# An attention block: joined maxima in a PSUM bank, and the value projection split by GpSimd

### Which function is being tuned?

```python
x_n = _group_norm(x, gn_w, gn_b)          # 32 groups
q = _conv1x1(x_n, wq, bq)                 # 256 -> 256 channels, k and v likewise
q, k, v = (to_heads(q), to_heads(k), to_heads(v))
attn = jnp.einsum('bhqd,bhkd->bhqk', q, k) * hd ** (-0.5)
attn = jax.nn.softmax(attn, axis=-1)
out = jnp.einsum('bhqk,bhkd->bhqd', attn, v)
out = out.transpose(0, 1, 3, 2).reshape(bsz, c, h, wd)
out = _conv1x1(out, wp, bp)
return x + out
```

### What was edited?

Two parts. First, the joined maxima of a unit are reduced into the PSUM bank of its last maximum instead of the SBUF tile `mx4`, the shift is scaled from there, and the semaphore that frees this bank (`s_mx_free`) is raised by the scaling and no longer by the last reduction; VectorE drains after that reduction, and the joining follows it directly in the slot. Second, for a value job ScalarE writes an fp32 copy `e32_v` of the bank and so frees it; GpSimd makes `v_hi` and `v_lo` from the copy, after the weighing that last read the old values, and VectorE has no part in it.

```diff
+        e32_v = sb("e32_v", [P, HALF])
-        mx4 = sb("mx4", [P, 2, 2, QT])
...
-                wait(sp, s_shift, joined(U))
+                wait(sp, s_mx_free, all_full(*(("one", U) if U < SINGLES else ("two", U // 2))))
...
-                if kind in "kq":
+                if kind in "kqv":
                     wait(pe, s_e32[kind], nth(i, j, b) + 1)
-                elif kind == "v":
-                    wait(pe, s_lo[kind], nth(i, j, b) + 1)
...
                 if kind == "v":
-                    nc.scalar.activation(v_rows(v_hi, i, j), bank[:, :].rearrange("p (n d) -> p n d", d=D), ACT.Copy,
-                                         scale=QKV_SCALE / (Z_SCALE * W_SCALE)).then_inc(s_hi["v"], 1)
+                    wait(act, s_lo["v"], nth(i, j, b))
+                    nc.scalar.activation(e32_v[:, :], bank[:, :], ACT.Copy,
+                                         scale=QKV_SCALE / (Z_SCALE * W_SCALE)).then_inc(s_e32["v"], 1)
...
+                if last_of(kind, n, j):
+                    then(last)
+                else:
+                    last.then_inc(s_mx_free, 1)
...
-                wait(dve, s_mx_free, all_full(*(("one", U) if U < SINGLES else ("two", V))))
+                width = len(units_joined(U))
+                wait(dve, s_mx_free, all_full(*(("one", U) if U < SINGLES else ("two", V))) - 1)
                 for h in units_joined(U):
                     wait(dve, s_shift_dma[h], 16 * (V - 1))
-                then(nc.vector.reduce_max(mx4[:, V % 2, heads, :], mx8[:, V % 2, heads, :, :], AX.X))
-                nc.vector.tensor_scalar(shift[:, V % 2, heads, :], mx4[:, V % 2, heads, :], -1.0 / M_SCALE,
-                                        P_LOG / SM_SCALE, ALU.mult, ALU.add).then_inc(s_shift, 1)
-
-            def low(kind, i, j, b):
-
-                wait(dve, s_hi[kind], nth(i, j, b) + 1)
-                nc.vector.scalar_tensor_tensor(out=v_rows(v_lo, i, j), in0=gen[:, :].rearrange("p (n d) -> p n d", d=D),
-                                               scalar=QKV_SCALE / (Z_SCALE * W_SCALE), in1=v_rows(v_hi, i, j),
-                                               op0=ALU.mult, op1=ALU.subtract).then_inc(s_lo[kind], 1)
+                bank = mxb[1] if U < SINGLES else mxb[0]
+                joint = bank[:, 0:width * QT].rearrange("p (h t) -> p h t", t=QT)
+                then(nc.vector.reduce_max(joint, mx8[:, V % 2, heads, :, :], AX.X))
+                nc.vector.tensor_scalar(shift[:, V % 2, heads, :], joint, -1.0 / M_SCALE, P_LOG / SM_SCALE,
+                                        ALU.mult, ALU.add).then_inc(s_mx_free, 1)
...
+            def split_values(i, j, b):
+
+                n = nth(i, j, b)
+                full = e32_v[:, :].rearrange("p (n d) -> p n d", d=D)
+                wait(pool, s_e32["v"], n + 1)
+                if n > 3:
+                    wait(pool, s_pv, last_weighing(i, j, b - 1) + 1)
+                nc.gpsimd.tensor_copy(v_rows(v_hi, i, j), full).then_inc(s_hi["v"], 1)
+                wait(pool, s_hi["v"], n + 1)
+                nc.gpsimd.tensor_tensor(v_rows(v_lo, i, j), full, v_rows(v_hi, i, j), ALU.subtract)\
+                  .then_inc(s_lo["v"], 1)
```

More of the change, by code:

```diff
@@ L198, in attention_block @@
         s_gen_full = sem("s_gen_full")
-        s_e32 = {n: sem(f"s_e32_{n}") for n in "kq"}
+        s_e32 = {n: sem(f"s_e32_{n}") for n in "kqv"}
         s_first_hi = {n: sem(f"s_first_hi_{n}") for n in "kq"}
@@ L215, in attention_block @@
         s_mx_free = sem("s_mx_free")
-        s_shift = sem("s_shift")
         s_shift_dma = [sem(f"s_shift_dma{h}") for h in range(2)]
@@ L354, in units_joined, with last_of, unit_of @@
             return range(U % 2, U % 2 + 1) if U < SINGLES else range(2)
+        def last_of(kind, n, j):
+            return place_of[kind, n, j] + 1 == all_full(kind, n)
+        def unit_of(kind, n, j):
+            return 2 * n if kind == "two" else n
         def complete_at(G):
-            done = [item for item in reduced_at(G) if place_of[item] + 1 == all_full(*item[:2])]
-            return [(2 * n if kind == "two" else n) for kind, n, _ in done]
+            return [unit_of(*item) for item in reduced_at(G) if last_of(*item)]
         def tile_of(half, tile):
@@ L399, in quarters, with last_weighing @@
             return slice(HALF + n * 2 * P, HALF + (n + 1) * 2 * P)
+        def last_weighing(i, j, b):
+            return b * SLOTS + (4 * i + 3) * SPU + 2 * j + 1
         def halves(j):
@@ L990, in row_max @@
                     tile, part = mx_part(n, j)
-                    nc.vector.reduce_max(mx8[:, n // 2 % 2, n % 2, tile, part:part + 1], mxb[j % 2], AX.X)\
-                      .then_inc(s_mx_free, 1)
+                    last = nc.vector.reduce_max(mx8[:, n // 2 % 2, n % 2, tile, part:part + 1], mxb[j % 2], AX.X)
                 else:
@@ L995, in row_max @@
                     bank = st[1] if in_scores_bank(n, j) else mx
-                    nc.vector.reduce_max(mx8[:, n % 2, :, tile, part],
-                                         bank[:, :].rearrange("p (h k) -> p h k", h=2), AX.X).then_inc(s_mx_free, 1)
+                    last = nc.vector.reduce_max(mx8[:, n % 2, :, tile, part],
+                                                bank[:, :].rearrange("p (h k) -> p h k", h=2), AX.X)
+                if last_of(kind, n, j):
+                    then(last)
+                else:
+                    last.then_inc(s_mx_free, 1)
             def row_shift(U):
                 V, heads = U // 2, slice(units_joined(U)[0], units_joined(U)[-1] + 1)
-                wait(dve, s_mx_free, all_full(*(("one", U) if U < SINGLES else ("two", V))))
+                width = len(units_joined(U))
+                wait(dve, s_mx_free, all_full(*(("one", U) if U < SINGLES else ("two", V))) - 1)
                 for h in units_joined(U):
                     wait(dve, s_shift_dma[h], 16 * (V - 1))
-                then(nc.vector.reduce_max(mx4[:, V % 2, heads, :], mx8[:, V % 2, heads, :, :], AX.X))
-                nc.vector.tensor_scalar(shift[:, V % 2, heads, :], mx4[:, V % 2, heads, :], -1.0 / M_SCALE,
-                                        P_LOG / SM_SCALE, ALU.mult, ALU.add).then_inc(s_shift, 1)
-            def low(kind, i, j, b):
-                wait(dve, s_hi[kind], nth(i, j, b) + 1)
-                nc.vector.scalar_tensor_tensor(out=v_rows(v_lo, i, j), in0=gen[:, :].rearrange("p (n d) -> p n d", d=D),
-                                               scalar=QKV_SCALE / (Z_SCALE * W_SCALE), in1=v_rows(v_hi, i, j),
-                                               op0=ALU.mult, op1=ALU.subtract).then_inc(s_lo[kind], 1)
+                bank = mxb[1] if U < SINGLES else mxb[0]
[3 more added lines that the diff above has]
+                                        ALU.mult, ALU.add).then_inc(s_mx_free, 1)
             def p_low(G):
@@ L1076, in slot @@
                 early = len(tops) - (len(single_maxima(G)) > 0)
-                todo = job_at(G - 2) if G % 2 == 0 else None
-                if todo and todo[0] == "v":
-                    low(*todo)
                 if slot_of(G - 1) is not None and lo_on_dve(G - 1):
@@ L1083, in slot @@
                     row_max(*item)
+                    if last_of(*item):
+                        row_shift(unit_of(*item))
                 if stat_at(G):
@@ L1094, in slot @@
                     row_max(*item)
-                for U in complete_at(G):
-                    row_shift(U)
+                    if last_of(*item):
+                        row_shift(unit_of(*item))
                 if G in (1, 2):
@@ L1177, in _ @@
                 row_max("one", 1, j)
-            low("v", 0, 0, 0)
             for j in range(2, 4):
@@ L1259, in slot @@
                     low_kq(pool, *todo)
+                if todo and todo[0] == "v":
+                    split_values(*todo[1:])
                 if slot_of(G - 1) is not None and not lo_on_dve(G - 1):
@@ L1303, in _ @@
             low_kq(pool, "q", 0, 1, 0)
+            split_values(0, 0, 0)
             for G in range(TOTAL):
```

### What did one profiled run look like?

How to read it: one execution, slowest core, us unless ns; L and a number is a source line. 1 busy time by engine, 2 the same in 40 slices (tenths; PEclk the granted TensorE clock), 3 DMA queues, 4 the chain that set the end, 5 groups by cost and what they waited for, 6 DMA issues and landing times.

```text
span 372.2 us, 11188 instructions
## 1 busy us (share of the span) xinstructions
PE 350.9 (94%) x4581; PEld 209.7 (56%) x4581; DVE 296.6 (80%) x461; ACT 302.4 (81%) x361; POOL 257.3 (69%) x226
## 2 busy tenths in 40 slices
PE   0999997799999999999999999999999999999996
PEld 0744564455656555655656556555656556555564
DVE  4789998978988788788988788778778778788474
ACT  1758876798879898988888899988888788888983
POOL 5043983758849798868949787868849586757822
PEclk9999998999999999999999999999999999999999
DMA  6046241033652332072462342031462342060113
GB/s 212 14 127 157 44 109 21 4 76 109 113 160 56 87 74 73 2 198 45 98 175 49 78 90 73 2 86 44 94 177 39 79 101 74 2 199 4 30 30 115
DMA packets 38731, 30.92 MB, mean 83 GB/s; under 512 B 23820, under 2 KB 31512, under 8 KB 38680
## 3 DMA queue, kind: packets, MB, share of 16 engines
q1 hardware_dynamic: 37936, 29.15, 32.4%
q10 hardware_dynamic: 744, 1.06, 0.8%
HBM read 9.44 MB, written 4.19 MB: 37 GB/s over the span
## 4 chain that ended last, share of the span: by engine, by line
PE 71%; DVE 12%; ACT 8%; issue 3%; SPq 3%; DMA 2%; DVEq 1%; ACTq 0%
PE gen L605 15%; PE st L727 13%; PE st L728 12%; PE pv L750 8%; PE pv L753 6%; PE pv L752 6%; DVE mx L996 5%; PE st L695 4%; ACT p L916 3%; PE mx L695 3%; DVE v_lo L1012 2%; ACT p_hi L911 2%; ACT v_hi L890 1%; SPq L535 1%; DVE p_lo L1022 1%
## 5 line engine op out<-in xcount | busy, mean ns | idle before, releaser
L911 ACT ACTIVATE p_hi<-st 128x1024 f16<-128x1024 f32 x127 | 130.6, 1028 | 48.2 <-PE st L728 47.5
L1251 POOL TENSOR_TENSOR p_lo<-p,p_hi 128x1024 f16<-128x1024 f32 x62 | 132.0, 2130 | 36.2 <-ACT p L916 36.1
L750 PEld LDWEIGHTS pv<-v_hi,p_hi 128*128 128x128 f16 x1024 | 93.7, 98 | 28.0 <-issue 16.5
L750 PE MATMUL pv<-v_hi,p_hi 128*128 128x65 f16 x1024 | 107.0, 195 | 0.3 <-DVE o L1030 0.2
L752 PE MATMUL pv<-v_lo,p_hi 128*128 128x64 f16 x1024 | 106.5, 193 | 0.0
L753 PE MATMUL pv<-v_hi,p_lo 128*128 128x65 f16 x1024 | 106.3, 194 | 0.0
L727 PE MATMUL st<-q_twice,k_both 128*128 128x512 f16 x256 | 97.4, 381 | 7.0 <-DVE mx L996 5.4
L1022 DVE TENSOR_TENSOR p_lo<-st,p_hi 128x512 f16<-128x512 f32 x126 | 80.8, 682 | 27.4 <-ACT st L916 27.0
L752 PEld LDWEIGHTS pv<-v_lo,p_hi 128*128 128x128 f16 x1024 | 94.2, 99 | 6.3 <-issue 0.3
L728 PE MATMUL st<-q_max,k_one 65*128 65x512 f16 x256 | 97.7, 382 | 0.0
L753 PEld LDWEIGHTS pv<-v_hi,p_lo 128*128 128x128 f16 x1024 | 94.2, 98 | 0.0
(11 more groups left out here) (182 smaller groups left out, 533.6 us busy)
## 6 DMA issues: line engine op xcount, KB each, us to landing
q_twice<-st_hi_q SPq DMA_DIRECT2D x64, 64.0 KB, 2.1
xres<-in_x_dram SPq DMA_DIRECT2D x4, 1024.0 KB, 5.2
out_dram<-y SPq DMA_DIRECT2D x13, 256.0 KB, 2.3
xin<-in_x_dram SPq DMA_DIRECT2D x6, 512.0 KB, 5.0
k_both<-st_hi_k SPq DMA_DIRECT2D x16, 128.0 KB, 2.3
k_one<-st_hi_k SPq DMA_DIRECT2D x16, 128.0 KB, 2.4
q_max<-st_lo_q SPq DMA_DIRECT2D x32, 64.0 KB, 2.1
k_both<-st_lo_k SPq DMA_DIRECT2D x16, 128.0 KB, 2.3
```

The source lines that it names most:

```text
L750: nc.tensor.matmul(pv_v[:, q, :], hi, vh, start=k == 0 and q == 0, stop=False, skip_group_check=True)
L911: nc.scalar.activation(p_hi[:, G % PR, :, :], scores, ACT.Exp, scale=SM_SCALE / M_SCALE)
L1251: nc.gpsimd.tensor_tensor(p_lo[:, G % PR, :, :], p_full(G), p_hi[:, G % PR, :, :], ALU.subtract)\
```

### How fast was the old version?

| | before |
|---|---|
| median of 3 runs | 370.49 us |
| the profiled execution, its span | 373.91 us, 372.2 us |
| PE busy | 350.9 us (94%) |
| ScalarE (ACT) busy | 302.4 us (81%) |
| VectorE (DVE) busy | 296.6 us (80%) |
| GpSimd (POOL) busy | 257.3 us (69%) |

### Faster or slower?

Faster: a run takes 1.3% less time than it did.

The changed kernel takes 366.69 us (median of 4 runs, 366.53 to 366.95). The kernel before, timed beside it, took 370.62 us (median of 4). The ratio over all runs is 0.9874 with a 95% interval from 0.9825 to 0.9923: faster, by 3.9 us as the medians say. One of the four runs before took 373.69 us and draws that ratio down; 366.69 to 370.5 is 0.990.

A forecast was written before the change was run, and what follows sets the result against it. TensorE, busy 94% of the span, was taken to bound the steady part. From 370.5 us, 4.8 us of gain and 0.3 us of loss gave 370.5 - 4.8 + 0.3 = 366.0 us, range 363.8 to 369.2 us.

The forecast's parts named there:

- The main cause: In slots with a value projection, VectorE's maxima reduction queues behind v_lo (0.69 us) and TensorE waits; the change removes this.
- The size of the gain: At TensorE's 13 waits for the maxima reduction: 0.37 us back each, 4.8 us, bounded by the waits' 5.4 us.
- GpSimd has room: GpSimd's added cast (0.61 us) and subtraction (1.15 us) for 16 jobs mostly fit; backlog about 1 us around residual/output splits.
- ScalarE keeps one pass: At a value job, ScalarE still makes one pass over the projections' bank.
- The later release of the last maximum's bank: Bank free 0.42 us later (155.46 to 155.88), next matmul into it near 156.1; loss 0.3 us in all.
- Nothing for the PSUM operands: At the joining and scaling of the shift, maxima in PSUM instead of SBUF were counted as no change in time.
- The strongest other side: Later bank release stalls TensorE 0.42 us at 18 shifts, 7.6 us, giving 373.3 us; slower by over 1% given 0.05.

### Why was the prediction right?

The prediction was 366.0 us (363.8 to 369.2), from 4.8 us of gain and 0.3 us of loss. The time is 366.69 us. The main term was right in its mechanism. The loss was sized too low (0.3 us, measured 1.4 us with the split in place), and the gain too (4.8 us, measured 5.2 us); the two errors partly cancel.

**The main cause.** The value split by GpSimd makes the kernel faster, and the first part of the change does not: with the split alone it took 365.27 us, 5.2 us less than the 370.5 us of before, while the joined maxima in PSUM alone left it at 370.68 us. Before, VectorE computed v_lo (0.69 us) behind ScalarE's v_hi and ahead of the reduction of the maxima that lie in the scores' bank; TensorE waited for that reduction 5.4 us in 13 places. After, that wait is 0.3 us in one place (0.8 us in two with the split alone). In the regular part, from the sixth shift to the last, the split alone takes off 250.78 - 247.65 = 3.1 us, for 12 value jobs; the rest of its 5.2 us lies in the first image and at the ends, which the disturbed profiles of before do not resolve.

In that regular part the list of waits counts 9 waits, of only 0.16 to 0.17 us each, 1.5 us in all, and the gain is twice that. The reason is how such a wait is counted: it begins at the end of the last matmul's 0.38 us, while the next one would have started 0.22 us behind that matmul's start. TensorE in the kernel before:

```profile
162.62 0.38 PE L605 MATMUL gen<-z_lo,w_hi_q 128*128 128x512 f16 x1
162.84 0.38 PE L605 MATMUL gen<-z_hi,w_lo_q 128*128 128x512 f16 x1
163.38 0.38 PE L727 MATMUL st<-q_twice,k_both 128*128 128x512 f16 x1 [0.17 <-DVE mx L996]
```

From start to start it takes 0.54 us where the pair before it takes 0.22 us: 0.32 us are lost at a wait listed with 0.17 us. Nine times 0.32 us is 2.9 of the 3.1 us.

**The size of the gain, 4.8 us for 13 waits of 0.37 us.** Near the truth in sum (5.2 us), not in how it spreads. The 0.37 us was one stretch of 10.67 us against two pairs of 5.15 us; after the change such a stretch takes 10.35 us, 0.32 us less. And 3.9 of the 5.4 us of waits lie in only 4 places of the first image. Two of these, of 2.0 and 1.4 us, come behind scalings of the shift of 1.38 and 1.83 us, which delayed VectorE as well; the second of them and one of 0.32 us have no v_lo just ahead, and that of 0.32 us is there after the change too. A mean over 13 waits of such different sizes fits by luck. Nor did the sum of the waits, 5.4 us, bound the gain as I had said, since a listed wait is less than what it costs.

**GpSimd has room: a cast of 0.61 us and a subtraction of about 1.15 us for each job mostly fit.** Right: 0.61 and 1.12 us, GpSimd from 69% to 78% busy, and TensorE has no wait of 0.2 us or more that names its values. The line it was read from was misread: the 3.60 us of idle time lie ahead of the cast of q, in wait for ScalarE's fp32 copy, and not behind the pair.

**ScalarE keeps one pass.** Right: the pass into the fp32 copy takes 0.60 us where that into v_hi took 0.61 us.

**The later release of the last maximum's bank, 0.3 us in all.** This is the term that was mis-sized: the first part of the change costs 366.69 - 365.27 = 1.4 us on top of the split, and 1.0 us in the regular part alone, on either kernel (250.78 to 251.79 us, and 247.65 to 248.69 us). The rest of the 1.4 us lies ahead of the first shift (24.05 us against 24.70 us from the start), where two profiles of the kernel before differ by 0.4 us too.

I had reckoned that the second matmul of a pair starts near 156.1 us anyway and so meets a bank that is free by 155.88 us. That left out the drain, which came with the later release: the joining starts 0.17 us behind the reduction and no longer 0.03 us. With the split alone TensorE starts the second matmul 0.24 us behind the first, and the scaling that began at 170.19 us has ended by then:

```profile
170.28 0.41 PE L698 MATMUL st<-st_hi_k,st_hi_q 64*128 64x512 f16 x2
170.52 0.38 PE L698 MATMUL mx<-st_hi_k,st_hi_q 64*128 64x512 f16 x2
```

With the whole change the scaling runs from 171.21 to 171.38 us, and the second matmul starts 0.14 us behind its end, 0.37 us behind the first:

```profile
171.15 0.41 PE L702 MATMUL st<-st_hi_k,st_hi_q 64*128 64x512 f16 x2
171.52 0.41 PE L702 MATMUL mx<-st_hi_k,st_hi_q 64*128 64x512 f16 x2
```

This happens at 4 of the 12 shifts (0.36 to 0.40 us in place of 0.24), and the stretches from these to the next shift are 0.16 to 0.20 us longer, 0.71 us in all. At the last of them TensorE waits 0.18 us for the scaling, and the stretch up to it is 0.28 us longer. The others differ by 0.05 us in sum, so these five places are the 1.0 us. It takes both the release and the drain: freeing the bank with the reduction again, the drain kept, brings the 0.24 us back (that kernel, with the joined maxima in SBUF, took 369.32 us); and with the release by the scaling but no drain, the second matmul could start, at the four places, within 0.01 us of when it does with the split alone. That last is an estimate, the scaling's end there plus the 0.14 us; such a kernel was not run.

**Nothing for the PSUM operands.** Wrong as a reading of the trace, though it hardly moved the sum. The scaling from SBUF took up to 1.83 us, as it ended with the GpSimd subtraction that was running; from PSUM it takes 0.16 or 0.17 us in all 18 places. I had read it in one place, where it took 0.17 us. What that is worth hangs on the order. On the kernel before, the first part as a whole left the time as it was (370.68 against 370.5 us), though it lost 1.0 us in the regular part; the place of the data alone was not tried there. In the changed order the kernel takes 372.42 us with the joined maxima in SBUF and 366.69 us with them in PSUM, 5.7 us, and the regular parts of the two traces differ by 5.6 us (the SBUF runs spread from 370.20 to 373.74 us, most with a granted clock of 0.994 or 0.995). There the scaling holds the bank, and TensorE waits for it 6.3 us in 7 places. Freeing the bank with the reduction again, still from SBUF, gives 369.32 us.

**The strongest other side: the later release of the bank stalls TensorE by 0.42 us at each of 18 shifts, 7.6 us.** It did not come, since the scaling is short from PSUM. With the scaling from SBUF it nearly did, 6.3 us of waits, and by another way than I told: few shifts with 1 to 2 us each instead of 18 with 0.42 us.

### What carries over to other kernels?

An instruction that both frees a bank and stands ahead of the one that frees another bank may have no good place on its engine: with v_lo behind the reduction the kernel took 381.88 us and ahead of it 370.5 us; copy out of the bank on the engine that reads it anyway, and do the rest elsewhere. Test the parts of a change apart: here one part gave 5.2 us and the other took 1.4 us of it. Before hanging a bank's release on a small VectorE instruction, look at the longest of its kind in the trace and not at the median, and see what GpSimd runs at that time.

### What did the hardware show that I had not expected?

- A VectorE scaling of 8 elements for each partition from SBUF to SBUF took 0.17 us when it began 0.01 us ahead of a GpSimd subtraction and 1.07 us when it began 0.11 us behind one. The joining reduction just ahead of it, also over SBUF, took 0.16 or 0.17 us in all 18 places of the kernel before, as at 70.07 us, while GpSimd worked.
- An explicit drain of VectorE behind a reduction of 1.22 us leaves 0.17 us idle, where the wait on its own semaphore left 0.03 us.
- A wait of TensorE that the profile lists with 0.17 us cost 0.32 us: its matmuls start 0.22 us apart while each takes 0.38 us, and across the wait they were 0.54 us apart.
- In both profiles of the kernel before, TensorE's clock fell to half for 3.4 us in the first image (worked out from the granted 0.98, 0.59 and 0.57 over stretches of 4 us), each time right behind a stretch in which it waited for VectorE (busy 2.01 of 4 us in the first, 2.40 in the second). Waiting alone did not bring it: with v_lo behind the reduction TensorE was busy 2.39 of the 4 us from 68 us on, and the clock stayed at 1.00. No trace of the changed kernel or an edited one shows the fall, but seven of ten runs of the changed kernel with the joined maxima in SBUF have a granted clock of 0.994 or 0.995. Ten runs with the joined maxima in PSUM alone kept within 370.12 to 370.88 us, at 0.999 or 1.00, while 15 of the 36 runs of before took 372.17 us or more.
